# A new order for the front of a two-part transformer kernel, an earlier GpSimd drain, and four PSUM banks for the feed-forward's first tile

## The edit

`plan_front` keeps its pieces but lays them out by a clock for every engine, now with SyncE and the transfers among them. A load's landing is estimated, and VectorE and GpSimd are given a piece only when the model has its input ready. The order in which row tiles are loaded becomes a fixed alternation of rows for the projection (R) and for layer norm (L). On GpSimd the drain moves ahead of the sixteen weight loads. In the feed-forward's first tile every second pair of chunks goes to the tensor that later accumulates w2, so that a chunk waits for the SiLU of the fourth chunk before it instead of the second, and the first w2 product waits for the 32nd SiLU. The diff, cut to its core:

```diff
+
+    xf = [("L", n) for n in range(5)]
+    for t in range(NTL):
+        for u in range(4):
+            if t >= 1:
+                xf.append(("R", 4 * (t - 1) + u))
+            if 4 * (t + 1) + u + 1 < NU:
+                xf.append(("L", 4 * (t + 1) + u + 1))
+    xf += [("R", 4 * (NTL - 1) + u) for u in range(4)]
+    xf_slot = {what: k for k, what in enumerate(xf)}
...
     def put(eng, item, dur, after=0.0):
-        clock[eng] = max(clock[eng], after + 0.15) + dur
-        state["seq"] += 1
+        clock[eng] = max(clock[eng], after + HOP) + dur
         order[eng].append(item)
         return clock[eng]
 
-    def put_sp(item, seq=None):
-        state["seq"] += 1
-        sp.append((state["seq"] if seq is None else seq, len(sp), item))
+    def when(time, fn):
+        later.append((time, len(later) + 1e-3 * len(jobs), fn))
+        later.sort(key=lambda e: e[0])
+
+    def known(key, margin=HOP):
+        return at.get(key, NEVER) + margin <= clock["pe"]
+
+    def transfer(item, megabytes, after, margin, key=None):
+
+        def start():
+            clock["sp"] = max(clock["sp"], clock["pe"]) + 0.35
+            clock["dma"] = max(clock["dma"], clock["sp"]) + megabytes / 0.17
+            order["sp"].append(item)
+            if key is not None:
+                at[key] = clock["dma"] + 2.2
+        when(after + margin, start)
+
+    def load_rows(k, after):
+        if k < len(xf):
+            transfer(("xf", k), 0.524, after, 0.8, ("xf", k))
+
+    def rows_free(what, after):
+        load_rows(xf_slot[what] + XF_SLOTS, after)
+
+
+    def idle_piece():
+        n = state["xm"]
+        if n < NU and known(("rs1", n)) and (n == 0 or known(("xT", n - 1), 0.0)):
+            state["xm"] += 1
+            at["xm", n] = put("dve", ("xm", n), 0.85)
+            rows_free(("L", n), at["xm", n])
+            return True
+        n = state["stats"]
+        if n < min(NU, state["xm"] + 1) and known(("xf", xf_slot["L", n])):
+            state["stats"] += 1
+            end = put("dve", ("stats", n), 1.75)
+            at["rs1", n] = put("pool", ("rs1", n), 1.0, end)
+            return True
+        n = state["quant"]
+        if n < NU and known(("rs2", n)) and (n == 0 or known(("xqT", n - 1), 0.0)):
+            state["quant"] += 1
+            at["xq", n] = put("dve", ("quant", n), 2.4)
+            if n % 4 == 3:
+                transfer(("g1", n // 4), 0.05, at["xq", n], 1.0)
+            return True
+        if halves:
+            kind, i = halves.pop(0)
+            end = put("dve", (kind, i), 1.1 if kind == "min2" and i % 2 else 0.72)
+            if kind == "min2" and i % 2:
+                at["rs2", i // 2] = put("pool", ("rs2", i // 2), 1.0, end)
+            return True
+        w = state["ternb"]
+        if w < TERN and known(("terna", w)):
+            state["ternb"] += 1
+            end = put("dve", ("ternb", w), 0.5)
+            load_weight(SUMS + w + W_SLOTS, end)
+            return True
+        w = state["wsum"]
+        if w < min(SUMS, state["pace"]) and known(("wl", w)):
+            state["wsum"] += 1
+            end = put("dve", ("wsum", w), 0.72)
+            load_weight(w + W_SLOTS, end)
+            return True
+        return False
+
+    def load_weight(w, after):
+        if w < SUMS + TERN:
+            transfer(("wload", w), 0.262, after, 0.8, ("wl", w))
+
+    def idle_pool():
+        w = state["terna"]
+        if w < min(TERN, state["pace"] - SUMS) and known(("wl", SUMS + w)):
+            state["terna"] += 1
+            at["terna", w] = put("pool", ("terna", w), 1.55)
+            return True
+        return False
...
     def advance():
         while later and later[0][0] <= clock["pe"]:
             later.pop(0)[2]()
-        while idle_work and clock["dve"] <= clock["pe"]:
-            idle_work.pop(0)()
-
-    def when(time, fn):
-        later.append((time, len(jobs) + state["seq"], fn))
-        later.sort(key=lambda e: e[:2])
+        while clock["dve"] <= clock["pe"] and idle_piece():
+            pass
+        while clock["pool"] <= clock["pe"] and idle_pool():
+            pass
 
     def pe(item, dur, after=0.0):
...
     def attend(st):
         t, hp, kc = steps[st]
         n = 8 * t + hp
+        idle(exp_end[st] + 0.1)
         if kc == 0 and n >= 1:
-            while clock["pe"] < at["av", n - 1] + 0.1 and fill(0.01) < 0.01:
-                pass
+            idle(at["av", n - 1] + 0.1)
         cols = 8 if kc < 4 * (t % NP) else 8 - 2 * (kc - 4 * (t % NP))
-        pe(("attend", st), 0.07 + 0.036 * cols, max(exp_end[st] + 0.1, at["av", n - 1] + 0.1 if kc == 0 and n else 0))
+        pe(("attend", st), 0.08 + 0.037 * cols)
...
-    ln1_stats(0)
-
+    heavy = [i for i, s in enumerate(steps) if 0 < s[0] < NP]
+    for k in range(XF_SLOTS):
+        load_rows(k, -0.8)
+    advance()
     for t in range(-1, NTL):
-        if t + 1 < NTL:
-            q = t + 1
-            new = [("xT", 4 * q + u) for u in range(4)]
-        else:
-            new = []
+        q = t + 1
+        new = [("xT", 4 * q + u) for u in range(4)] if q < NTL else []
...
         if t == NP + 1:
-            new = [("W", 0)] + new
+            new += [("W", 0)]
...
         if t == NTL - 1:
-            put_sp(("ahead", 0))
+            transfer(("ahead", 0), 1.4, clock["pe"], 2.0)
         for j, st in enumerate(mine):
             hp, kc = steps[st][1:]
             o = max(0, kc - 4 * (t % NP))
-            pe(("logits", st), 0.33 + (0.1 if kc >= 4 * (t % NP) else 0.0) - 0.07 * o,
-               exp_end.get(st - 2, 0.0) + 0.1)
+            idle(exp_end.get(st - 2, 0.0) + 0.1)
+            pe(("logits", st), 0.34 + (0.12 if kc >= 4 * (t % NP) else 0.0) - 0.07 * o)
             at["log", st] = clock["pe"]
-            exp_end[st] = put("act", ("exp", st), (1.1, 0.87, 0.63, 0.42)[o],
+            exp_end[st] = put("act", ("exp", st), (1.12, 0.91, 0.69, 0.48)[o],
                               max(clock["pe"], at["cb", t]))
...
             if heavy[0] <= st <= heavy[-1]:
-                while state["wunit"] < SUMS * (st - heavy[0] + 1) // len(heavy):
-                    weight_unit()
+                state["pace"] = SUMS * (st - heavy[0] + 1) // len(heavy)
             if t == NTL - 1:
-                while state["wunit"] < SUMS + TERN * (j + 1) // len(mine):
-                    weight_unit()
-        if t + 1 < NTL:
+                state["pace"] = SUMS + TERN * (j + 1) // len(mine)
...
-    pend += [("O", 8 * t + i) for i in range(8)] + [("xqT", 4 * t + u) for u in range(4)]
+    pend += [("xqT", 4 * t + u) for u in range(4)] + [("O", 8 * t + i) for i in range(8)]
     flush(lambda k, n: True)
-    while later or idle_work:
-        clock["pe"] = max([clock["pe"]] + [e[0] for e in later[:1]] + [clock["dve"]])
+    while later or halves or state["ternb"] < TERN:
+        clock["pe"] += 0.2
         advance()
...
+            gp.drain()
             for i, (W, t_w) in enumerate(((KW, t_kw), (VW, t_vw), (QW, t_qw), (OW, t_ow))):
                 for q in range(4):
                     gp.dma_start(out=W[:, q * 2048:(q + 1) * 2048],
                                  in_=t_w[:, q * 2048:(q + 1) * 2048]).then_inc(w_loaded[i][q], 16)
-            gp.drain()
             for item in order["pool"]:
                 if item[0] == "rs1":
...
+    def place(G):
+
+        if G < 32 and G % 4 >= 2:
+            return ops, (G % 2) * 1024
+        return hps, (G % 2) * 1024
...
                 T, hc = divmod(G, 32)
-                po = (G % 2) * 1024
+                bank, po = place(G)
                 xo = (T % 2) * 4112
                 if hc == 0:
                     pe.wait_ge(xt_loaded[T % 2], 16 * (T // 2 + 1))
-                if G >= 2:
+                if G >= 34:
                     pe.wait_ge(silu_out, G - 1)
+                elif G >= 4:
+                    pe.wait_ge(silu_out, G - 3)
...
                 for fc in range(8):
                     wsl = w1q[:, hc * 1024 + fc * 128:hc * 1024 + (fc + 1) * 128]
-                    pe.matmul(hps[:, po:po + 257], wsl, xqt[:, xo + fc * 514:xo + fc * 514 + 257],
+                    pe.matmul(bank[:, po:po + 257], wsl, xqt[:, xo + fc * 514:xo + fc * 514 + 257],
                               start=(fc == 0), stop=(fc == 7))
...
                 h.then_inc(w1_ps, 1)
 
             def conv(C):
-                po = (C % 2) * 1024
+                bank, po = place(C)
                 pe.wait_ge(h_ready, C + 1)
                 pe.wait_ge(dg_ready, C + 1)
                 for j in range(3):
-                    h = pe.matmul(hps[:, po:po + 512],
+                    h = pe.matmul(bank[:, po:po + 512],
                                   dgb[:, (C % 3) * 384 + j * 128:(C % 3) * 384 + (j + 1) * 128],
                                   Hbq[:, (C % 2) * 514 + j:(C % 2) * 514 + j + 512],
...
+                if m == 0:
+                    pe.wait_ge(silu_out, 32)
                 if half == 0:
...
```

(131 more changed lines are left out.)

1 line of the change is left out of this document (removed).

## What the kernel has to compute

```python
x = x + attention(layernorm(x))     # 16 heads of 64, causal softmax, Q, K, V and output weights
x = x + ffn(layernorm(x))
def ffn(x):                         # both products with quantised operands
    h = bit_linear(x, w1)           # x to 8-bit steps per row, w1 to -1, 0, 1 by its mean |w|; 1024 -> 4096
    h = silu(depthwise_conv1d(h))   # 3 taps along the rows, per channel, plus bias
    return bit_linear(h, w2)        # 4096 -> 1024
```

## The kernel as it stood

| | us |
|---|---|
| time, median of 3 runs | 2566.55 |
| lowest and highest of the 3 | 2560.68, 2627.08 |
| profiled execution: its own time | 2573.79 |
| profiled execution: span of the slowest core | 2572.3 |
| spans of the 8 cores | 2551.9 to 2572.3 |
| TensorE matmul busy in the span | 2165.3 (84%) |
| VectorE, ScalarE, GpSimd busy | 1270.4, 911.3, 843.6 |

### One profiled run, no edit

How to read it: one execution, slowest core, us unless ns; L and a number is a source line. 1 busy time by engine, 2 the same in 40 slices (tenths; PEclk the granted TensorE clock), 3 DMA queues, 4 the chain that set the end, 5 groups by cost and what they waited for, 6 DMA issues and landing times. The chain is left out here.

```text
span 2572.3 us, 46030 instructions; the slowest of 8 cores (2551.9 to 2572.3 us)
## 1 busy us (share of the span) xinstructions
PE 2165.3 (84%) x16194; PEld 1231.3 (48%) x16194; DVE 1270.4 (49%) x2270; ACT 911.3 (35%) x1066; POOL 843.6 (33%) x1185
## 2 busy tenths in 40 slices
PE   0688878888777878888864768999999999999998
PEld 0344434444433444444432545666666666666653
DVE  0234636447435452513434667464656556474744
ACT  0244446666642445568840432111111111111110
POOL 1221110201011111014731335455555546463710
PEclk9999899999888999989986999999999999999999
DMA  9211454435523422323544430100101010100011
GB/s 163 43 50 46 109 69 136 95 96 129 103 62 73 34 66 18 75 9 98 160 81 72 144 113 24 46 25 27 44 26 46 25 46 25 46 26 21 12 43 41
DMA packets 94820, 165.31 MB, mean 64 GB/s; under 512 B 17544, under 2 KB 42248, under 8 KB 94600
## 3 DMA queue, kind: packets, MB, share of 16 engines
q1 hardware_dynamic: 92296, 153.97, 25.4%
q0 software_dynamic: 2304, 8.39, 2.0%
HBM read 137.14 MB, written 33.58 MB: 66 GB/s over the span
## 5 line engine op out<-in xcount | busy, mean ns | idle before, releaser
L904 ACT ACTIVATE a_pt<-a_lp,a_cb 128x1024 bf16<-128x1024 f32 (+3 forms) x640 | 614.3, 988 | 468.3 <-PE a_lp L732 245.4
L1485 POOL TENSOR_SCALAR f_dg<-c_idb,h_c 128x128 bf16<-128x128 bf16 x768 | 556.5, 740 | 541.7 <-PE f_hp L1397 519.2
L1385 PE MATMUL f_hp<-h_x,h_w 128*128 128x257 bf16 x2048 | 478.7, 275 | 55.4 <-ACT f_h L1466 33.8
L1436 PE MATMUL f_op<-f_w2q,f_hq 128*128 128x512 fp8e4 x2048 | 490.8, 382 | 19.0 <-DVE f_hq L1582 9.8
L1466 ACT ACTIVATE f_h<-f_hp,h_c 128x512 bf16<-128x512 f32 x256 | 176.1, 688 | 864.7 <-PE f_hp L1397 864.7
L1387 PE MATMUL f_hp<-h_x,h_w 128*128 128x257 bf16 x2048 | 479.7, 277 | 0.0
L1514 DVE TENSOR_TENSOR f_h<-f_hp,h_c 128x514 bf16<-128x514 f32 x256 | 177.2, 692 | 391.3 <-PE f_hp L1387 391.3
L1436 PEld LDWEIGHTS f_op<-f_w2q,f_hq 128*128 128x128 bf16 x2048 | 198.8, 98 | 272.4 <-issue 46.0
L775 PE MATMUL a_fp<-h_c,h_w 128*128 128x512 bf16 x1024 | 278.4, 399 | 50.0 <-DVE a_tt L1096 24.0
L750 PEld LDWEIGHTS a_av<-a_v,a_pt 128*128 128x128 bf16 x4352 | 214.8, 101 | 198.4 <-issue 119.3
L750 PE MATMUL a_av<-a_v,a_pt 128*128 128x65 bf16 x4352 | 250.2, 199 | 61.0 <-DVE a_at L1085 59.5
(11 more groups left out here) (115 smaller groups left out, 1877.5 us busy)
## 6 DMA issues: line engine op xcount, KB each, us to landing
a_ws<-w SPq DMA_DIRECT2D x192, 256.0 KB, 3.3
a_xf<-x SPq DMA_DIRECT2D x64, 512.0 KB, 4.3
f_wst<-w SPq DMA_DIRECT2D x32, 512.0 KB, 3.9
out<-f_ob SPq DMA_DIRECT2D x32, 512.0 KB, 3.0
h_x<-xq_s SPq DMA_DIRECT2D x8, 1028.0 KB, 6.9
x_s<-a_x SPq DMA_DIRECT2D x32, 256.0 KB, 4.7
xq_s<-a_xt SPq DMA_DIRECT2D x16, 512.0 KB
f_x<-x_s SPq DMA_DIRECT2D x32, 256.0 KB, 3.7
```

The source lines that it names most:

```text
L904: act.activation(ptil[:, (st % 4) * 1024:(st % 4 + 1) * 1024].rearrange("p (h q) -> p h q", h=2)[:, :, o:512], Lps[:, (st % 2) * 1024:(st ...
L1385: pe.matmul(hps[:, po:po + 257], wsl, xqt[:, xo + fc * 514:xo + fc * 514 + 257], start=(fc == 0), stop=(fc == 7))
L1436: h = pe.matmul(ops[:, bank * 512:(bank + 1) * 512], hq[:, hc * 512 + v * 128:hc * 512 + (v + 1) * 128], w2q[:, hc * 1024 + oh * 512:hc * ...
L1485: h = gp.tensor_scalar(dgb[:, (C % 3) * 384 + j * 128:(C % 3) * 384 + (j + 1) * 128], ident_bf[:, :], cw_t[:, j * 32 + hc:j * 32 + hc + 1] ...
```

## Timing with the edit

The kernel now needs 4.0% less time.

The changed kernel takes 2469.23 us (median of 4 runs, 2468.75 to 2469.8). Against the kernel before, the ratio is 0.9603 with a 95% interval of 0.9541 to 0.9666: about 4% faster, where some 2.6% were forecast. In some executions the cores of one die or of both show a lower granted clock and the kernel takes some per cent longer; every ratio here leaves such executions out.

What follows compares the result with a forecast made beforehand. The prediction saw limits in three places: the start held by a drain, the front by TensorE's waits for VectorE, the feed-forward's first tile by the SiLU's bank. 2566 - 8 - 30 - 27 = 2501 us; predicted 2500, range 2455 to 2548.

Steps and rivals of the forecast that it cites:

- The drain: Start of the kernel: the drain moved ahead of the weight loads gives about 8 us, counted as 6 to 10.
- moving the drain frees it: Start: the first row scale on GpSimd, begun only at 70.29 us, no longer waits behind the sixteen weight loads.
- The prediction's other half: Start: SyncE, not past its padding stores before 69.13 us, fetches the fourth row tile that keys need; some 3 us earlier.
- The order: Rest of the front: a reorder that knows when loads land takes 30 us of TensorE's 83.5 us of waits for VectorE.
- two of TensorE's waits: Front: 59.5 us for the weighted attention output and 24.0 us for the bank of the turned output.
- The four banks: Feed-forward's first tile: four banks remove TensorE's 33.8 us wait for the SiLU to free its bank; 27 us net.
- a little: Feed-forward's first tile: part of the SiLU gain returns as waits for the hidden eviction, leaving 27 us net of 33.8.
- The strongest way to no gain: Front: new order trades VectorE's waits for others, gives nothing or loses 10 us; about 2535 to 2545 us; within 2%, 0.34.

## Review

### Why the forecast was right, and which terms were mis-sized

The main cause of the measured 4% is one thing in the new order: a row tile's statistics enter VectorE's list only when the planner's model has the tile landed. With the old order and only this added (the drain and the four banks of the change kept), the kernel took 2463.45 us, a ratio of 0.9547 (0.9487 to 0.9607), as fast as the whole change. With the new order and only this taken away, its profiled execution took 2540 us (ratio 0.9832, 0.977 to 0.9893), and VectorE's waits for row tiles, 82.0 us before and none after, were back at 79.9 us.

The forecast was 2500 us, a gain of some 65 us from three terms: 8 for the drain, 30 for the order of the front, 27 for the four banks. Direction and range held; the sizes did not. That the time fell into the range (2455 to 2548) is in part luck: the order gave three times its term, and the other two, about 18 us too large together, took some of that back.

- *The drain, forecast 8 us.* It gave nothing that can be told from noise. The step that failed was "moving the drain frees it". The row scale on GpSimd has a second drain between its two operations, which now stands 55.15 us behind the same loads, and both drains end 0.8 to 0.9 us after the last of these loads has landed. The first key matmul came at 85.2 us on the slowest core before and 84.7 us after. In the mean of the cores it came 1.9 us later with the whole change and 2.0 us earlier with the moved drain beside the old order. The new order also made the chain ahead of the keys longer: on the slowest core the first transpose came 4.6 us earlier (67.76 instead of 72.37 us), as its loads landed earlier, but VectorE then took the copy of each transposed tile ahead of the next row's statistics, and the fourth transpose came at 82.14 instead of 83.11 us. When the second drain was replaced by a semaphore for the first row, the first transpose moved to 57.45 us and the keys still began at 84.1 us in the mean. The prediction's other half, that SyncE's late fourth row load holds the keys, agrees with that run: the load went out at 66.47 us and the statistics had to wait for it until 78.14 us.
- *The order, forecast 30 us, "the least certain term".* It gave 88.0 us on the slowest cores. The mechanism was right, pieces that wait for a load stand ahead of what TensorE needs, but the size was mis-set: it was taken from two of TensorE's waits (83.5 us) and cut to about a third on the guess that other waits would come up. These two alone fell by 54.7 us, to 28.8. Two more things were left out. VectorE waited 82.0 us in 17 places for row tiles, a view that the prediction did not use. Behind 13 of the 17 TensorE waited more than 3 us each, 70.6 us together, of which 20.6 us stood under other names than the two. And TensorE pays twice: after one such wait of 6.66 us its granted clock, 1.00 before it, was 0.50 for the next 3.9 us, and it fell so at all 13. The page "TensorE: Matmul & The Clock Gate" of the Trainium skill describes this in its section "HAM oscillation — how this bites in real kernels": where each group of matmuls is followed by a wait for data, the next group starts at the low clock every time. The 0.50 behind the 13 waits agrees. With the landing of rows added to the old order, TensorE's idle time on the slowest core fell by 52.2 us and its busy time, for the same matmuls, by 32.8 us.
- *The four banks, forecast 27 us.* They gave 16.7 us on the slowest core, and 17 us also beside the old order (135.9 us in the mean of the cores, 153.0 before). The wait for the SiLU fell from 33.8 to 2.8 us as forecast. What was mis-sized is "a little" that returns: the waits of the convolution for VectorE's eviction took 15.8 us of that back. Ahead of each of these evictions VectorE waits for ScalarE's scaling of w2 and then has the rounding of w2 and the running maximum and minimum to do.

The strongest way to no gain, that the new order trades VectorE's waits for others, did happen in part and was cheap: its waits for the loads of the weight sums rose from 46.0 to 75.2 us, and the kernel still came out 4% faster. A better filled list of TensorE was not the cause either: without the filling of its waits for the exponent the ratio was 0.9559 (0.948 to 0.9637), the same within the intervals.

What stays open: the rest of the new order (weight loads in the model, new costs, GpSimd's list) was not taken apart. With the landing of rows alone the time left no gain for it to explain, but without it the new order was still about 1% ahead of the old one (0.9832 and 0.993).

### What to carry to other kernels

Where an engine follows a list that was fixed ahead, put a piece that needs a load into the list at the load's landing, not at the moment its buffer comes free: here this alone moved the ratio from 0.993 to 0.9547 in one order, and from 0.9832 to 0.9603 in another. To size such waits, read the waits of the engine that stands between the load and TensorE, not only TensorE's own, and add what the clock costs after each of them. Before counting on a drain that is moved, look for the next drain on the same engine, and before counting on more banks, for the next engine in the same loop.

### What the hardware showed beyond expectation

A drain on GpSimd behind the loads that it had issued held the engine until they had landed: 59.85 us before the change, 55.15 us after it, at another place in its list. The next operation came 0.86 us after the last landing before, and 0.79 us after it in the changed kernel, alike on all cores although the landings differ (64.1 to 69.9 us in the changed kernel). With a semaphore in the drain's place the next operation ran 0.3 us later (10.67 and 11.01 us). The Trainium skill says on the page "PSUM — Partial Sum Buffer", section "Engine vs sequencer instructions", that a drain waits for the engine to go fully idle; here the loads in flight counted as work.

Two stores of padding, issued while the weight loads kept the DMA engines busy (0.99 of the time from 27 to 56 us), held SyncE's queue for 28.27 us in the changed kernel:

```profile
27.57 28.27 SPq L675 DMA_DIRECT2D xq_s<-a_zp  x2
```

The padding stores behind them went out from 55.88 us on, and the queue was past the last at 66.01 us; the load of the fourth row tile stands behind them all and went out at 67.58 us. With the second drain of the first row scale replaced by a semaphore, that tile's slot was free at about 57 us, and this queue alone held its load until 66.47 us. The same two stores for the second sequence, at 61.36 us with the DMA engines less busy (0.43 from 61 to 66 us), took 4.00 us.
